# Four-tile 0/1 rows written tile by tile, with each code repeated fourfold by GpSimd

## The edit

Each slot now holds one tile after another, each contiguous. So that the comparison still has four neighbouring elements innermost in every operand, GpSimd writes each code of a group four times (`spread_codes`) into two pairs of buffers, which share room with later weights; W1 and W2 of GIN (`W12`) are therefore loaded after the builds. The codes of the group after next are loaded as soon as a group's are spread, ahead of the adjacency's store.

```diff
-        by_lo = [edge_cols[...].bitcast(BF).rearrange("p (d j) -> p d j", j=CODES) for i in range(4)]
-        by_key = [edge_cols[...].bitcast(BF).rearrange("p (d j) -> p d j", j=CODES) for i in range(4)]
+        by_lo = [edge_cols[...].bitcast(BF).rearrange("p (j d) -> p j d", j=CODES) for i in range(4)]
+        by_key = [edge_cols[...].bitcast(BF).rearrange("p (j d) -> p j d", j=CODES) for i in range(4)]
+        spread = [[t.bitcast(BF).rearrange("p (w r) -> p w r", r=CODES) for t in of]
+                  for of in ((neg_rows[:, 0:2 * P], neg_rows[:, 2 * P:4 * P]), (rows[:, 4 * P:6 * P], W12[:, :]))]
...
+            late_loads += [(W1s, W1), (W2s, W2)]
...
                 for g in range(DENSE):
+                    if g + 2 < DENSE:
+                        sp.wait_ge(codes_spread, g + 1)
+                        load_codes(g + 2, g % 2)
                     store_adjacency(g, PAIRS_IN_GROUP if g < FULL_GROUPS else PAIRS_IN_GROUP // 4)
-                    if g + 2 < DENSE:
-                        load_codes(g + 2, g % 2)
...
+            def spread_codes(g):
+                s = g % 2
+                pool.wait_ge(codes_in[s], 16 * (g // 2 + 1))
+                if g >= 2:
+                    pool.wait_ge(one_hots, (g - 1) * BUILDS)
+                for t in range(2):
+                    last = nc.gpsimd.tensor_copy(spread[s][t], codes[s][:, t, :].unsqueeze(2).broadcast_to([P, P, CODES]))
+                last.then_inc(codes_spread, 1)
             align_edges()
             pool.wait_ge(prep_done, 1)
+            spread_codes(0)
             gather_rest(REST_SAGE1, (h_table, P))
+            for g in range(1, DENSE):
+                spread_codes(g)
...
-                        last = nc.tensor.matmul(bank[6 + h][...], by_lo[k % 4][:, :, j], by_key[k % 4][:, :, j],
+                        last = nc.tensor.matmul(bank[6 + h][...], by_lo[k % 4][:, j, :], by_key[k % 4][:, j, :],
...
             def place_one_hots(g, s, builds, pair):
+                in_fours = lambda t: t.rearrange("p j (d r) -> p j d r", r=CODES)
+                in_all = lambda t: t.rearrange("p (d r) -> p d r", r=CODES).unsqueeze(1).broadcast_to([P, CODES, t.shape[-1] // CODES, CODES])
                 for k in builds:
                     if k == 0:
-                        dve.wait_ge(codes_in[s], 16 * (pair + 1))
+                        dve.wait_ge(codes_spread, g + 1)
                     dve.wait_ge(built, (g * BUILDS + k) * 2 + 2)
                     slot = k % 4
-                    of = lambda t: codes[s][:, t, k * CODES:(k + 1) * CODES].unsqueeze(1)
-                    V.tensor_tensor(by_lo[slot], code[:, 0:P, :], of(0).broadcast_to([P, P, CODES]), ALU.is_equal)
-                    V.tensor_tensor(by_key[slot], code, of(1).broadcast_to([P, KEYS, CODES]), ALU.is_equal).then_inc(one_hots, 1)
+                    of = lambda t, n: spread[s][t][:, k * CODES:(k + 1) * CODES, :].unsqueeze(2).broadcast_to([P, CODES, n // CODES, CODES])
+                    V.tensor_tensor(in_fours(by_lo[slot]), in_all(code[:, 0:P]), of(0, P), ALU.is_equal)
+                    V.tensor_tensor(in_fours(by_key[slot]), in_all(code), of(1, KEYS), ALU.is_equal).then_inc(one_hots, 1)
```

More of the change, by code:

```diff
@@ L58 @@
 CREDIT = 4
-WEIGHT_LOADS = 21
-LATE_LOADS = 4
+WEIGHT_LOADS = 19
+LATE_LOADS = 6
 NORM_DVE = 30
@@ L124, in gnn_stack @@
         wt = sb("wt", COLS)
-        neg_row = [sb(f"neg_row{h}", GROUPS + 4) for h in range(2)]
+        neg_rows = sb("neg_rows", 4 * P)
+        neg_row = [neg_rows[:, h * (GROUPS + 4):(h + 1) * (GROUPS + 4)] for h in range(2)]
         blk_i = sb("blk_i", GROUPS + 4, I32)
@@ L167, in gnn_stack @@
         Wcat = [sb(f"Wcat{l}", (R + 1) * P) for l in range(2)]
-        W1s, W2s = sb("W1s", P), sb("W2s", P)
+        W12 = sb("W12", 2 * P)
+        W1s, W2s = W12[:, 0:P], W12[:, P:2 * P]
         rows = sb("rows", 7 * P)
@@ L233, in gnn_stack @@
         deg_own = H[:, 5000:5000 + DENSE * NODES_IN_TILE].rearrange("p (c r) -> p c r", r=NODES_IN_TILE)
[L234 to L237, removed]
+        code = rows[:, 3 * P:3 * P + KEYS // 2].bitcast(BF)
+        code_f = O[:, 5488:5488 + KEYS]
+        by_lo = [edge_cols[:, i * 256:(i + 1) * 256].bitcast(BF).rearrange("p (j d) -> p j d", j=CODES) for i in range(4)]
+        by_key = [edge_cols[:, 1024 + i * 392:1024 + (i + 1) * 392].bitcast(BF).rearrange("p (j d) -> p j d", j=CODES) for i in range(4)]
+        spread = [[t.bitcast(BF).rearrange("p (w r) -> p w r", r=CODES) for t in of]
+                  for of in ((neg_rows[:, 0:2 * P], neg_rows[:, 2 * P:4 * P]), (rows[:, 4 * P:6 * P], W12[:, :]))]
         codes = [t[:, :].bitcast(BF).rearrange("p (t w) -> p t w", t=2) for t in codes_s]
@@ L307, in gnn_stack @@
         same_used = sem("same_used")
-        repeats_ready = sem("repeats_ready")
         repeats_t = sem("repeats_t")
@@ L313, in gnn_stack @@
         codes_in = [sem(f"codes_in{i}") for i in range(2)]
+        codes_spread = sem("codes_spread")
         flagged = sem("flagged")
@@ L550, in _ @@
             loads += [(root_s, root.rearrange("l i o -> i l o")),
-                      (comp_b[:, :], comp.rearrange("l r n -> (l r n)").partition_broadcast(P)),
-                      (W1s[:, :], W1), (W2s[:, :], W2)]
+                      (comp_b[:, :], comp.rearrange("l r n -> (l r n)").partition_broadcast(P))]
             loads += [(row, v.partition_broadcast(P)) for row, v in (
@@ L714, in _ @@
                            allow_small_or_imprecise_dtypes=True).then_inc(consts, 1)
-            nc.gpsimd.iota(code_f, [[1, KEYS], [0, CODES]], base=0, channel_multiplier=0,
+            nc.gpsimd.iota(code_f, [[1, KEYS]], base=0, channel_multiplier=0,
                            allow_small_or_imprecise_dtypes=True).then_inc(consts, 1)
@@ L1253, in _ @@
             count_same(HALO - 1, 0, CHUNKS, P, 6, 6, 0)
-            pe.wait_ge(repeats_ready, 1)
+            pe.wait_ge(same_ready, HALO)
             for ch in range(CHUNKS):
@@ L1279, in build @@
                     for j in (2 * h, 2 * h + 1):
-                        last = nc.tensor.matmul(bank[6 + h][:, j % 2 * KEYS:(j % 2 + 1) * KEYS], by_lo[k % 4][:, :, j], by_key[k % 4][:, :, j],
+                        last = nc.tensor.matmul(bank[6 + h][:, j % 2 * KEYS:(j % 2 + 1) * KEYS], by_lo[k % 4][:, j, :], by_key[k % 4][:, j, :],
                                                 start=True, stop=True)
@@ L1706, in _ @@
             dve.wait_ge(consts, 5)
-            V.tensor_copy(code, code_f.rearrange("p (d j) -> p d j", j=CODES)).then_inc(ident_done, 1)
+            V.tensor_copy(code, code_f).then_inc(ident_done, 1)
             dve.wait_ge(dst_deg_in, 16 * EDGE_LOADS)
@@ L2290, in relation_counts @@
                 ch(V.tensor_scalar(repeat[:, 0:4 * P], bank[6][:, :], 1.0, None, ALU.add))
-                V.tensor_scalar(repeat[:, 4 * P:], bank[7][:, 0:COLS - 4 * P], 1.0, None, ALU.add).then_inc(repeats_ready, 1)
+                V.tensor_scalar(repeat[:, 4 * P:], bank[7][:, 0:COLS - 4 * P], 1.0, None, ALU.add).then_inc(same_ready, 1)
                 dve.wait_ge(repeats_t, 1)
```

## The computation

```python
def _mean_aggregate(x, src, dst):
    summed = jax.ops.segment_sum(x[src], dst, num_segments=N)
    deg = jax.ops.segment_sum(jnp.ones((src.shape[0],), x.dtype), dst, num_segments=N)
    return summed / jnp.maximum(deg, 1.0)[:, None]
def _sage_conv(x, src, dst, Wl, bl, Wr):
    out = _mean_aggregate(x, src, dst) @ Wl.T + bl + x @ Wr.T
    return out / jnp.maximum(jnp.linalg.norm(out, axis=-1, keepdims=True), L2_EPS)
...
# layer 0 (SAGE): two _sage_conv with relu and batch norm between them
h = jnp.maximum(_layernorm(x, axis=-1), 0.0)
x = x + _L0_gnn_ref(h, edge_index, ...)
# layer 1 (relational), layer 2 (GIN, with W1 and W2), layer 3 (attention)
```

## The kernel as it stood

| what | value |
|---|---|
| time, median of 3 | 5882.75 us (5877.44 to 5894.03) |
| span of the profiled execution | 5889.7 us |
| TensorE busy (PE) | 3488.8 us, 59% |
| weight loads busy (PEld), beside it | 2347.3 us, 40% |
| VectorE busy (DVE) | 2346.7 us, 40% |
| GpSimd busy (POOL) | 2262.0 us, 38% |
| ScalarE busy (ACT) | 1356.1 us, 23% |

### Profiler output for the unedited kernel

One profiled execution on the slowest core, in us unless ns is written; L12 is line 12 of the kernel. 1 busy time (PEld: TensorE's weight loads), 2 busy tenths in 40 slices (PEclk: granted clock), 3 DMA queues, 4 the chain that ended last, 5 costly groups with the idle time before them and its releaser, 6 DMA issues.

```text
span 5889.7 us, 68338 instructions
## 1 busy us (share of the span) xinstructions
PE 3488.8 (59%) x18857; PEld 2347.3 (40%) x18858; DVE 2346.7 (40%) x6053; ACT 1356.1 (23%) x2994; POOL 2262.0 (38%) x2340
## 2 busy tenths in 40 slices
PE   5599996998633334333333333337995566566566
PEld 3255553444422223222232332333444455445445
DVE  7756566114322222222122222223116555555556
ACT  2555451001200000000000000001003555555555
POOL 3000001000366666665666666661002444444442
PEclk8699998999756665666555555557996677777767
DMA  2111113222522222222111111113220222122112
GB/s 70 52 68 46 67 45 130 92 87 91 156 56 69 66 68 65 65 69 66 45 46 45 45 45 46 46 43 121 87 109 16 43 45 44 41 43 45 45 41 57
DMA packets 264711, 371.66 MB, mean 63 GB/s; under 512 B 63251, under 2 KB 200250, under 8 KB 256298
## 3 DMA queue, kind: packets, MB, share of 16 engines
q1 hardware_dynamic: 186790, 251.51, 12.8%
q0 software_dynamic: 74464, 114.31, 8.5%
q10 hardware_dynamic: 3364, 4.69, 0.3%
HBM read 261.10 MB, written 109.21 MB: 63 GB/s over the span
## 4 chain that ended last, share of the span: by engine, by line
PE 21%; issue 17%; another core or an unknown queue 13%; DVE 8%; POOL 8%; DVEq 6%; DMA 1%; ACT 1%; ACTq 0%; POOLq 0%; SPq 0%
POOL GS L719 8%; PE psum L1375 7%; PE psum L1535 5%; DVEq L1877 3%; DVE GS L1877 3%; PE psum L1321 3%; PE psum L1562 2%; DMA GS<-xw_table,stage 1%; DVEq L1884 1%; PE psum L1468 1%; PE psum L1469 1%; PE psum L1529 1%; PE psum L1300 1%; DVE O L2514 0%
## 5 line engine op out<-in xcount | busy, mean ns | idle before, releaser
L719 POOL DMA_INDIRECT GS<-xw_table,stage x1664 | 1574.4, 946 | 1444.9 <-issue 1075.0
L1375 PE MATMUL psum<-HA,HT 128*128 128x512 fp8e4 (+1 forms) x5733 | 1251.5, 369 | 54.2 <-DVE HT L2060 54.2
L1321 PE MATMUL psum<-GS 128*128 128x96 f32 x3328 | 688.6, 383 | 652.7 <-DMA GS<-xw_table,stage 576.6
L1321 PEld LDWEIGHTS psum<-GS 128*128 128x128 f32 x3328 | 635.2, 289 | 701.6 <-issue 698.2
L719 POOL DMA_INDIRECT HA<-p_table,stage x624 | 602.1, 965 | 734.4 <-ACT stage L1085 509.2
L1375 PEld LDWEIGHTS psum<-HA,HT 128*128 128x128 bf16 x5733 | 554.0, 100 | 632.5 <-DVE HT L2060 55.2
L1877 DVE TENSOR_SCALAR GS<-iota,HT,wt 128x96 f32<-128x96 f32 x1680 | 473.4, 348 | 454.9 <-issue 453.3
L1891 DVE TENSOR_TENSOR HA<-HA,psum 128x96 f32 x208 | 52.8, 254 | 1388.2 <-remote 964.7
L1300 PE MATMUL psum<-Wcat,HT 128*128 128x512 f32 x196 | 177.1, 1057 | 459.9 <-DVE HT L2349 410.7
L1039 ACT ACTIVATE HA<-psum 128x392 fp8e4<-128x392 f32 x784 | 349.4, 494 | 344.0 <-PE psum L1280 331.2
L815 ACT ACTIVATE stage<-edge_cols 128x16 int32 (+1 forms) x104 | 22.2, 216 | 1551.1 <-PE psum L1321 693.6
(11 more groups left out here) (383 smaller groups left out, 4221.3 us busy)
## 6 DMA issues: line engine op xcount, KB each, us to landing
HT<-dst_rows SPq DMA_DIRECT2D x212, 256.0 KB
xw_table<-HT SPq DMA_DIRECT2D x100, 512.0 KB, 3.2
HA<-adj SPq DMA_DIRECT2D x26, 1600.0 KB, 6.4
adj<-HA SPq DMA_DIRECT2D x13, 3136.0 KB, 9.5
HA<-adj SPq DMA_DIRECT2D x26, 1536.0 KB, 9.7
GS<-xw_table,stage POOLq DMA_INDIRECT x1664
HA<-p_table,stage POOLq DMA_INDIRECT x624
h_table<-HA SPq DMA_DIRECT2D x4, 960.0 KB, 5.6
```

Of the source, the lines that this page charges most:

```text
L719: nc.gpsimd.indirect_dma_start(out=to, out_offset=None, in_=table, in_offset=bass.IndirectOffsetOnAxis(ap=idx, axis=0)).then_inc(done, 16)
L1321: last = nc.tensor.matmul(bank[h][:, 0:WINDOW], G3[g][:, j, :], S_pair[h][:, t, :], start=(t == 0), stop=(t == 2 * GT - 1))
L1375: last = nc.tensor.matmul(bank[s][:, 0:w], Hs4[:, b, t, :], adj_tile[s][:, b * GW:b * GW + w], start=(b == 0 and t == 0), stop=(b == SRCS ...
```

## Forecast, written ahead of the run

The prediction took TensorE to bound the first SAGE product, where it both multiplies and builds. Cheaper build matmuls (118 us), less 2 us for the first repeat and 5 us of waits, gave 111 us: 5771 us, range 5742 to 5802.

## Measured

Run time went down by 1.6%.

The changed kernel took 5793.79 us (median of 4, 5778.13 to 5796.76), against 5888.39 us for the kernel before in the same comparison: ratio 0.9842, interval 0.9815 to 0.9869. That is 95 us less. The kernel before was run 13 times more beside the experiments, with a median of 5881.40 us; against those runs the change saves 88 us.

The account below looks back on a forecast made before the run.

Parts of the forecast that it names:

- That TensorE bounds the first product and that the step of four is what costs: First SAGE product: TensorE is the limit; builds cost about 244 us, 170 ns per small matmul, because operands step four elements.
- 90 ns for a contiguous build matmul, an estimate: Builds in the first SAGE product: 196 columns at 0.43 ns plus some ns of overhead, saving 82 ns per matmul.
- 118 us: First SAGE product: gain from cheaper build matmuls, 82 ns x 1440.
- 70 ns for a 128-column matmul: TensorE: a bf16 matmul with operands side by side takes 9.2 us / 132, weight load included.
- That VectorE's comparisons keep their duration: Builds: two comparisons stay at 424 + 559 ns, since the innermost run remains four elements on all operands.
- the way to a slower kernel (comparisons at half their rate): First group grows some 10 us and the stride is not what costs: 5893 us; chance of slower 0.03.
- 2 us for GpSimd's first repeat on the path: GpSimd's repeats run a group ahead, so only the first stands on the path, costing some 2 us.
- That the later weight loads cost nothing: Weights loaded later because of the change: they cost nothing.
- "Say 5 us" that return as waits: First SAGE product: some gain returns as waits for evictions or one-hots, 5 us.
- the 47 us that it forecast for a group: First SAGE product: a group falls from about 58 to 47 us, against 31 us of VectorE comparisons for 32 builds.
- the sum of 111 us: Whole kernel: net gain, 118 - 2 - 5 us.

Follow-up runs that it names:

- run 13: Not a label but part of "run 13 times more": the kernel before, unchanged, run 13 times beside the experiments; median 5881.40 us.

## Review

### Why the prediction held, and which of its terms was off

The main cause is the read of the moving operand. A build multiplies 128 weight columns with 196 moving columns per tile. With the 196 columns four bf16 elements apart a matmul took 172 ns at the full granted clock, and side by side it takes 85 ns. TensorE was the limit of the first SAGE product (busy in 654 of the 665 us from 260 us on, before the change), so the last build started at 837.2 instead of 922.9 us. With TensorE's read of the moving operand alone put back to steps of four (it then multiplies other 0/1 values, in the same number), the last build started at 922.2 us and the kernel took 5877.6 us; with the weights' read alone put back, at 841.2 us and 5789.95 us.

The prediction's steps, one by one:

- **That TensorE bounds the first product and that the step of four is what costs: right.** It had compared 0.88 ns per column in the builds with 0.43 ns in the wide matmuls. It spoke of both operands; only the moving one matters, the weights account for 4 us.
- **90 ns for a contiguous build matmul, an estimate: near, 85 ns were measured.** For the 1440 matmuls inside the product this term becomes 87 ns x 1440 = 125 us instead of 118 us. The overhead in the estimate leaned on 70 ns for a 128-column matmul, which is busy time divided by the count and holds the tail of the last matmul of each run; from one start to the next such a matmul took 56 ns (twelve in 0.67 us, 306.18 to 306.85), or 0.44 ns a column, with next to no overhead.
- **That VectorE's comparisons keep their duration: right.** They last 433 and 559 ns after, 424 and 559 ns before, so the way to a slower kernel (comparisons at half their rate) did not come about.
- **2 us for GpSimd's first repeat on the path: right in size.** VectorE's first comparison waited 1.3 us.
- **That the later weight loads cost nothing: right.** From the last relational matmul to the last of GIN's product it was 439.6 us before and 440.4 us after.
- **"Say 5 us" that return as waits: this is the term that was mis-sized.** The stage gained 86 us, not 125: 39 us came back. The builds stand behind whole source blocks, by turns three and six wide matmuls apart. Three take 0.65 us, but ScalarE needs 0.89 us for a build's two evictions, and the next build can't write the banks earlier. While a build's matmuls took 0.69 us that was hidden; with 0.34 us it became a wait of TensorE: the waits for evictions grew from 29.9 us before to 81.8 us after, within 500 us, counted at the weight loads alone. With the builds at even distances of four or five wide matmuls, the changed kernel's last build started at 801.2 us and it took 5754.28 us; the same edit changed nothing in the kernel before (5883.14 us, ratio 1.0002). The prediction had weighed VectorE's busy time against a whole group and ScalarE's not at all. Such a sum would not have shown the wait either: 64 evictions of 0.49 us are 32 us of the 47 us that it forecast for a group. One eviction pair has to be laid beside the shortest distance of two builds, which the timeline before shows (three wide matmuls from 264.46 to 265.13 us).

So the time fell in the upper part of the forecast range (5793.79 us against 5771 us, range 5742 to 5802): the sum of 111 us stood against 86 us in the stage and 95 us in all. The two misses leaned opposite ways: the price of the matmuls was 7 us better than forecast, the waits 34 us worse. The other 9 us belong to no step, and that they brought the time nearer to the forecast is luck: they lie in the relational passes, which do the same work in both kernels and took 2455.7 us before and 2444.4 us after, but 2448.7 us in the layout before and 2448.0 us in the changed one when the builds stood at even distances. Against the median of 13 further runs of the kernel before, 5881.40 us, the change saved 88 us.

### What to carry to other kernels

Put a matmul's moving operand side by side in SBUF, even if another engine then has to write it in another order: here a step of four bf16 elements, the only step that was measured, doubled the price of a matmul at full clock (172 against 85 ns), while the same step in the weights was worth about 4 us of the stage. When the work between two uses of a PSUM bank gets shorter, lay the eviction beside the shortest distance of two uses, not beside the mean of the stage. Interleaved work is then best spread by the finest unit that the loop has: here by single matmuls instead of whole source blocks, which brought back 36 us with the shorter matmuls and nothing with the longer ones.

### What the runs showed of the hardware

The price of the stepped read is measured at the full clock only. In the build of group 0, where the granted clock was 0.50, the lower of its two levels (1.2 of 2.4 GHz), the builds follow each other almost as fast with either layout. Timeline of TensorE before, and after:

```profile
195.70 0.86 PE L1280 MATMUL psum<-edge_cols 128*128 128x196 bf16 x4 [0.41 <-ACT HA L1039]
196.98 0.87 PE L1280 MATMUL psum<-edge_cols 128*128 128x196 bf16 x4 [0.41 <-ACT HA L1039]
```

```profile
196.18 0.81 PE L1298 MATMUL psum<-edge_cols 128*128 128x196 bf16 x4 [0.44 <-ACT HA L1057]
197.43 0.81 PE L1298 MATMUL psum<-edge_cols 128*128 128x196 bf16 x4 [0.44 <-ACT HA L1057]
```

A build comes every 1.28 us before and every 1.25 us after. Four stepped matmuls span 0.86 to 0.87 us at this clock and 0.87 us at full clock; four contiguous ones span 0.81 us here and 0.50 us at full clock. But at the lower clock the builds of both kernels wait for ScalarE, before the first matmul (0.41 and 0.44 us) and again before the third (0.18 and 0.19 us, at its weight load), so what the step costs there is not shown by these rows.

At full clock a matmul with its moving operand stepped by four bf16 elements took 172 ns, and 85 ns with it contiguous. The Trainium skill's page "SBUF — State Buffer" (section "Door 1: The DMA port swizzle") says that reads keep full bandwidth with two hits to a line of 16 bytes, so that bf16 may be stepped by up to eight elements for free. By that rule a step of four would have cost nothing and the change gained nothing; it measured 172 against 85 ns, and the measurement decides.

VectorE and GpSimd hold each other up where the first repeats overlap the comparisons. The timeline after, at the start of group 0 (L777 is a repeat, L1791 and L1792 are the comparisons):

```profile
179.86 0.84 POOL L777 COPY rows<-codes 128x512 bf16<-128x512 bf16 x1
180.15 0.97 DVE L1792 TENSOR_TENSOR edge_cols<-rows,neg_rows 128x784 bf16<-128x784 bf16 x1
...
180.65 0.94 POOL L777 COPY W<-codes 128x512 bf16<-128x512 bf16 x1
181.04 0.82 DVE L1791 TENSOR_TENSOR edge_cols<-rows,neg_rows 128x512 bf16<-128x512 bf16 x1
```

These comparisons take 0.97 and 0.82 us, where 0.56 and 0.42 us are usual, and these repeats 0.84 and 0.94 us, where 0.61 us is usual. The Trainium skill's page "SBUF — State Buffer" (section "Who interferes with whom") has a VectorE instruction with two SBUF inputs contend with a GpSimd instruction that reads SBUF, and the trace agrees (0.97 against 0.56 us). From 290 us on one comparison beside each pair of repeats lasts 0.77 to 0.84 us instead of 0.42 us, while the repeats keep their 0.61 us. That is about 0.4 us a group, in a stage where VectorE waited 129 us of 500 for TensorE.
